# A gated delta rule on one core: another order in four loop bodies, the state's decay on VectorE, projection weights in two loads

**Profiler page.** How to read it: one execution, slowest core, us unless ns; L and a number is a source line. 1 busy time by engine, 2 the same in 40 slices (tenths; PEclk the granted TensorE clock), 3 DMA queues, 4 the chain that set the end, 5 groups by cost and what they waited for, 6 DMA issues and landing times. The chain is left out here.

```text
span 3639.4 us, 129802 instructions
## 1 busy us (share of the span) xinstructions
PE 3025.3 (83%) x52554; PEld 2553.6 (70%) x52554; DVE 2484.2 (68%) x4838; ACT 2149.0 (59%) x6299; POOL 1677.6 (46%) x2628
## 2 busy tenths in 40 slices
PE   3888888888888888888889888888888888894592
PEld 2777777777777777777777777777777777773271
DVE  5766777667767767676677767776777776776624
ACT  3666666666666666666666666666666666663011
POOL 3544444445444445444445544554454454442163
PEclk7999999999999989999999999999999999996655
DMA  2121111112121112111121212121112111120385
GB/s 60 37 38 37 38 35 37 37 31 43 32 44 35 38 36 43 31 37 40 28 49 32 43 30 46 35 43 31 43 36 38 38 30 43 32 45 6 87 199 158
DMA packets 131930, 165.62 MB, mean 46 GB/s; under 512 B 18388, under 2 KB 123188, under 8 KB 130740
## 3 DMA queue, kind: packets, MB, share of 16 engines
q1 hardware_dynamic: 125656, 148.35, 17.7%
q0 software_dynamic: 5632, 8.26, 1.3%
HBM read 138.39 MB, written 18.15 MB: 43 GB/s over the span
## 5 line engine op out<-in xcount | busy, mean ns | idle before, releaser
L1127 POOL TENSOR_TENSOR rn<-ssq,pow_half 128x4 f32<-128x4 f32 x130 | 155.3, 1194 | 1509.1 <-DVE ssq L980 1509.1
L532 PE MATMUL bank<-xT,w_proj 128*128 (+1 forms) x2096 | 606.9, 416 | 138.4 <-issue 114.6
L953 DVE SCALAR_TENSOR_TENSOR conv<-raw,conv_w_kq,conv 128x256 f32<-128x256 f32 x786 | 639.9, 854 | 7.1 <-ACT conv L809 4.2
L1005 DVE TENSOR_TENSOR plus_one<-rounds,ident_half 128x256 f32<-128x256 f32 x776 | 430.4, 568 | 283.4 <-ACT rounds L854 283.4
L623 PE MATMUL pair_bank<-rounds,plus_one 64*64 64x64 f32 x10336 | 299.2, 229 | 276.4 <-DVE plus_one L1005 276.4
L532 PEld LDWEIGHTS bank<-xT,w_proj 128*128 128x128 f32 x2096 | 384.4, 204 | 195.1 <-issue 144.5
L854 ACT COPY rounds<-pair_bank 128x384 f32<-128x384 f32 x1036 | 441.4, 479 | 81.5 <-PE pair_bank L623 81.5
L623 PEld LDWEIGHTS pair_bank<-rounds,plus_one 64*64 64x64 f32 x10336 | 238.0, 141 | 324.4 <-issue 324.4
L623 PE MATMUL pair_bank<-rounds 64*64 64x64 f32 x18640 | 457.0, 233 | 2.9 <-DVE plus_one L1005 2.9
L623 PEld LDWEIGHTS pair_bank<-rounds 64*64 64x64 f32 x18640 | 380.5, 145 | 46.4 <-issue 46.4
L800 ACT COPY raw<-bank 128x512 f32<-128x512 f32 x262 | 153.8, 587 | 364.2 <-PE bank L532 364.1
(11 more groups left out here) (284 smaller groups left out, 6967.9 us busy)
## 6 DMA issues: line engine op xcount, KB each, us to landing
g_blk<-g_rows SPq DMA_DIRECT2D x264, 192.0 KB, 3.7
e_blk<-e_rows SPq DMA_DIRECT2D x260, 128.0 KB, 4.2
w_gate_up<-in_w_gate_up SPq DMA_DIRECT2D x64, 192.0 KB, 3.5
w_proj<-in_w_proj SPq DMA_DIRECT2D x17, 512.0 KB, 4.2
table<-zeros_wide SPq DMA_DIRECT2D x32, 264.0 KB, 5.2
part<-table SPq DMA_DIRECT2D x16, 512.0 KB, 8.8
w_down<-in_w_down SPq DMA_DIRECT2D x32, 192.0 KB, 4.4
w_z<-in_w_proj SPq DMA_DIRECT2D x17, 256.0 KB, 3.9
```

The source lines that it names most:

```text
L532: mm = te.matmul(bank[bk][:, place * 2 * BLK:(place + 1) * 2 * BLK], w, x, start=(kt == 0), stop=(kt == KT - 1))
L953: v_.scalar_tensor_tensor(out=conv[:, 2 * i + t], in0=raw[:, 2 * i + t, :, w:w + BLK], scalar=conv_w[i][:, t, w:w + 1], in1=conv[:, 2 * i ...
L1005: mm = v_.tensor_tensor(plus_one[:, v].rearrange("p b u x -> p (b u) x"), rounds[:, v, (i - 1) % 2, :, :, L_].rearrange("p b u x -> p (b u ...
L1127: g.tensor_tensor(rn[:].rearrange("p w b -> p (w b)"), ssq[:].rearrange("p w b -> p (w b)"), k.pow_half[:, 0:2 * B], ALU.pow).then_inc(s[" ...
```

**Old kernel.**

| what | value |
|---|---|
| time, median of 3 runs | 3647.54 us (3617.42 to 3648.33) |
| the profiled execution | 3641.09 us, span 3639.4 us |
| TensorE (PE) busy | 3025.3 us, 83% |
| VectorE (DVE) busy | 2484.2 us, 68% |
| ScalarE (ACT) busy | 2149.0 us, 59% |
| GpSimd (POOL) busy | 1677.6 us, 46% |
| granted TensorE clock, mean | 0.891 |

**Task.**

```python
B, S, HID = (2, 1024, 256); NK, NV, DK, DV = (16, 32, 128, 128)
A = -(einsum('bhnid,bhnjd->bhnij', k_beta, kc) * decay) * strict
Tm = solve_triangular(eye - A, eye, lower=True, unit_diagonal=True)
u = einsum('bhnij,bhnjv->bhniv', Tm, v_beta)
kcd = einsum('bhnij,bhnjd->bhnid', Tm, k_beta * exp(gc)[..., None])
def step(St, inp):
    attn = einsum('bhid,bhjd->bhij', q_i, k_i) * dec_i
    v_new = u_i - einsum('bhid,bhdv->bhiv', kcd_i, St)
    inter = einsum('bhid,bhdv->bhiv', q_i * exp(g_i)[..., None], St)
    out_i = inter + einsum('bhij,bhjv->bhiv', attn, v_new)
    St_new = St * exp(g_last)[..., None, None] + einsum('bhid,bhiv->bhdv', k_i * exp(g_last - g_i)[..., None], v_new)
    return (St_new, out_i)
```

**Modification.** VectorE's update multiplies the state by its decay and adds the new part in four instructions that read PSUM; GpSimd's `decay_state` and its buffer are gone. All four bodies list their pieces in another order: three rounds of the inverse for n+1 (4 to 6) and three for n+2 (1 to 3) in one step of TensorE, the sums of squares for n+3 instead of n+2, the values and the corner of the inverse in other places. `turn_u` now always signals and has its own wait. The projection weights lie in two tiles, for k and q, and for v, that are loaded apart. The block of decays `e_blk` is asked for one block ahead, not two. In the four bodies the diff shows the new lines only, since the old ones stand above.

```diff
@@ -480,16 +484,14 @@
...
-            sp.wait_ge(s["qg_ready"], 1)
-            load_e(0, 1)
-                    sp.wait_ge(s["qg_ready"], n + 2)
-                    load_e(*ahead(2))
+                    sp.wait_ge(s["qg_ready"], n + 1)
+                    load_e(*ahead(1))
...
+                        sp.wait_ge(s["projected_kq"], n + 4)
+                        load_projection(pair + 1, 0)
                         sp.wait_ge(s["conv_steps_kq"], 6 * n + 24)
                         load_conv_w(pair + 1, 0)
                         sp.wait_ge(s["projected_v"], n + 4)
-                        load_projection(pair + 1)
+                        load_projection(pair + 1, 1)
                     if rr == NB - 2:
                         sp.wait_ge(s["projected_z"], n + 2)
                         load_w_z(pair + 1)
...
+                pe.wait_ge(s["w_v_in"], 16 * (m // NB) + 16)
                 wait(pe, "ssq_out", m)
                 project(m, V_, 1, 0)
 
...
+                this = in_register(pe, m + 1)
+                ready()
+                pe.wait_ge(s["l_ready"], this)
                 for b in range(B):
                     for u in range(2):
                         for d in range(2):
                             h = u_half(d)
                             mm = te.matmul(turned_out[h, b, u], rounds[h, v, 0, b, u, L_], k.ident[h, h], start=True, stop=True)
-                if at_start(m):
-                    mm.then_inc(s["u_turned"], 1)
+                mm.then_inc(s["u_turned"], 1)
 
             def a_round(m, v, i):
 
 
                 w = (i - 1) % 2
+                if i == 1 and at_start(m):
+                    pe.wait_ge(s["u_out"], 1)
+                    pe.wait_ge(s["one_1"], 1)
 
                 def product(out, left, right):
                     def one(b, u, d):
...
-                if i < 6:
+                if i < 5:
                     mm.then_inc(s[f"round_{i}"], 1)
 
             def cross(m, v):
...
                     mm.then_inc(s["y_projected"], 1)
 
             def body(n, j):
+                m0, m1, m2, m3 = (n + by for by in range(4))
                 has0, has1, has2 = (begun(n, by) for by in range(3))
+                q0, q1, q2, q3 = ((j + by) % 4 for by in range(4))
+                v0, v1, v2, v3 = ((j + by) % 2 for by in range(4))
                 project_k(m3)
                 if has1:
                     turn(m1, q1, v1, 0)
+                if has0:
+                    values(m0, v0)
+                if has1:
+                    ones_added(m1, 4)
+                    a_round(m1, v1, 4)
                 project_q(m3)
                 if has2:
                     gram(m2, q2)
                 if has0:
+                    read_queries(m0, v0)
+                if has1:
+                    ones_added(m1, 5)
+                    a_round(m1, v1, 5)
+                if has2:
+                    turn_u(m2, v2)
+                if has0:
+                    attend(m0, q0)
+                if has1:
+                    turn(m1, q1, v1, 1)
+                    ones_added(m1, 6)
+                    a_round(m1, v1, 6)
+                if has2:
+                    a_round(m2, v2, 1)
                 if has1:
                     project_z0(m1)
+                project_v0(m3)
+                if has1:
                     project_z1(m1)
                 if has0:
+                    grow(m0, v0)
                 if has1:
+                    ones_added(m2, 2)
+                    cross(m1, v1)
                 if has2:
+                    if at_start(m2):
+                        ones_added(m2, 2)
+                    a_round(m2, v2, 2)
                 if has0:
+                    turn_core(m0)
                 project_v1(m3)
                 if has1:
+                    read_keys(m1, q1)
+                    ones_added(m2, 3)
+                    corner(m1)
                 if has2:
+                    if at_start(m2):
+                        ones_added(m2, 3)
+                    a_round(m2, v2, 3)
                 if has0:
+                    project_out(m0, 0)
+                sum_squares(m3)
                 if has0:
+                    project_out(m0, 1)
 
             pe.wait_ge(s["started"], 1)
             pe.wait_ge(s["zeros_ready"], 2)
...
-                if at_start(m):
-                    act.wait_ge(s["u_turned"], 1)
-                else:
-                    act.wait_ge(s["round_5"], m)
+                act.wait_ge(s["u_turned"], m + 1)
                 mm = a.copy(rounds[:, v, 0, :, :, U_], turned_out)
                 if isinstance(m, int):
                     mm.then_inc(s["u_out"], 1)
 
             def take_round(m, v, i):
-                act.wait_ge(s[f"round_{i}"], m + 1)
+                if i < 5:
+                    act.wait_ge(s[f"round_{i}"], m + 1)
+                else:
+                    act.wait_ge(s["u_turned"], m + 2)
                 for b in range(B):
                     if i < 5:
                         mm = a.copy(rounds[:, v, i % 2, b, :, U_:PROD + 1], rounds_out[:, b])
...
-            def take_diagonal(m, v):
+            def take_diagonal(m, v, d):
 
                 act.wait_ge(s["round_1"], m + 2)
-                for h in (u_half(1), u_half(0)):
-                    a.copy(inv[h, v, :, :, h].rearrange("p u b x -> p b u x"), tail_out[h])
+                h = u_half(d)
+                a.copy(inv[h, v, :, :, h].rearrange("p u b x -> p b u x"), tail_out[h])
 
             def take_corner(m, v):
 
...
+                m0, m1, m2, m3 = (n + by for by in range(4))
                 has0, has1, has2 = (begun(n, by) for by in range(3))
+                q0, q1, q2, q3 = ((rr + by) % 4 for by in range(4))
+                v0, v1, v2, v3 = ((rr + by) % 2 for by in range(4))
+                if has1:
+                    token_major(m1, q1, v1, 0)
+                if has0:
+                    take_values(m0)
+                if has1:
+                    take_round(m1, v1, 4)
                 take_raw(m3, 0)
                 if has2:
+                    tanh_conv(m2, 1)
                 if rr == NB - 3:
                     act.wait_ge(s["conv_w_kq_in"], 16 * (pair + 2))
                 first_tap(m3, 0)
                 if has2:
+                    take_u(m2, v2)
                 if has1:
                     take_round(m1, v1, 5)
+                if has0:
+                    core_squares(m0)
+                if has1:
+                    take_diagonal(m1, v1, 1)
+                    take_diagonal(m1, v1, 0)
                 if has2:
+                    take_round(m2, v2, 1)
                 if has1:
+                    token_major(m1, q1, v1, 1)
+                if has0:
+                    core_scaled(m0)
                 tanh_conv(m3, 0)
                 if has1:
                     take_cross(m1)
                 if has2:
+                    take_round(m2, v2, 2)
+                decays(m3)
+                if has1:
+                    tanh_z(m1)
+                square_kq(m3, q3)
+                take_raw(m3, 1)
+                if has1:
+                    take_corner(m1, v1)
+                if has2:
+                    take_round(m2, v2, 3)
                 if rr == NB - 3:
                     act.wait_ge(s["conv_w_v_in"], 16 * (pair + 2))
                 first_tap(m3, 1)
...
-            def update(m, reset):
-                dve.wait_ge(s["s_decayed"], m + 1)
+            def update(m, v, reset):
                 dve.wait_ge(s["grown"], m + 1)
-                flat = lambda t: t[:].rearrange("p b u d -> p (b u d)")
                 if reset:
                     v_.memset(state[:], 0.0).then_inc(s["s_updated"], 1)
                 else:
-                    v_.tensor_tensor(flat(state), bank[6][:], flat(state_d), ALU.add).then_inc(s["s_updated"], 1)
+                    for b in range(B):
+                        for u in range(2):
+                            mm = v_.scalar_tensor_tensor(out=state[:, b, u], in0=state[:, b, u], scalar=s_dec[:, v, b, u:u + 1],
+                                                         in1=by_unit(6)[:, b, u], op0=ALU.mult, op1=ALU.add)
+                    mm.then_inc(s["s_updated"], 1)
 
             def gate(m, v):
                 dve.wait_ge(s["core_turned"], m + 1)
...
+                m0, m1, m2, m3 = (n + by for by in range(4))
                 has0, has1, has2 = (begun(n, by) for by in range(3))
+                q0, q1, q2, q3 = ((rr + by) % 4 for by in range(4))
+                v0, v1, v2, v3 = ((rr + by) % 2 for by in range(4))
                 if has2:
                     convolve(m2, 1, 3)
                 if has1:
                     add_one(m1, v1, 5)
                 if has2:
+                    make_l(m2, v2)
+                convolve(m3, 0, 1)
+                if has2:
+                    add_one(m2, v2, 1)
                 if has1:
                     add_one(m1, v1, 6)
+                if has2:
+                    silu_v(m2, v2)
```

(107 more changed lines are left out.)

82 lines of the change are left out of this document (removed).

**Outcome.** The edit saved 12.5% of the run time.

The changed kernel takes 3185.92 us (median of 10 runs, 3177.25 to 3193.60) against 3642.97 us (10 runs, 3617.42 to 3672.28): a ratio of 0.8754, 95% interval 0.8734 to 0.8774. That is 457 us less. The forecast was 3448 us, in a range of 3370 to 3570.

The account below looks back on a forecast made before the run. The prediction took TensorE to bound the loop, busy 2677 of 3100 us. Shorter round waits, 1.55 us a step over 128 steps, made 198 us less: 3448 us, range 3370 to 3570.

Parts of the forecast that it names:

- TensorE bounds the loop: In the loop from 250 to 3350 us, TensorE is the limit, busy 2677 of 3100 us; VectorE is next with 2187.
- The round waits: TensorE's waits for VectorE's plus_one in rounds of the inverse: 2.16 us a step, of which 1.2 to 1.9 would go.
- the loop's end would stay: End of TensorE's loop, once in four steps: 3.99 us with only issue seen, 1.0 us a step, expected to remain.
- The sum: Whole kernel: 1.55 us x 128 steps = 198 us less, more or less by new waits, giving 3448 us.
- The update: VectorE's state update grows from 0.68 to an estimated 1.1 us, with over 7 us a step free on VectorE.
- The split weight load: Loading the projection weights in two parts removes at most a microsecond in a head pair, 16 in all.
- The strongest way to the other side: Closest hand-overs of the new order each wait about 1.2 us, two or three times a step: 3755 us; slower, chance 0.06.

**Why the forecast had the direction right and the size too small.**

The kernel became 457 us faster, 3643 to 3186 us. It was forecast at 3448 us, 198 us less, below half of what came. The main cause of the gain is that TensorE no longer stands still waiting for VectorE in the inverse's rounds: this gave 2.00 of the 3.6 us by which a step got shorter. Its clock no longer falls behind such waits, another 0.9 us, and the gap at the end of its loop is gone, 0.74 us.

- That TensorE bounds the loop was right. It was busy 86% of the loop before and 96% after.
- The round waits were taken at 2.16 us a step, with 1.2 to 1.9 us expected to go. The traces show 2.12 us before and 0.12 after. The term was too small by 0.45 us a step, about 58 us, because the new order leaves nearly nothing of the wait. Its source was not seen: VectorE was late because GpSimd's operations of 1.5 to 1.9 us on SBUF held its taps, the multiply-adds of the convolution (854 ns where 478 is the free time), and the plus_one of round 6, the addition between two rounds (1.48 us where 0.42 is). With those GpSimd operations cut to an eighth or less and VectorE untouched, no round waited and the kernel took 3257 us. With the plus_one alone put ahead of the third tap it took 3372 us. Beside both, the kernel before took 3490 to 3503 us in its quicker runs and 3607 to 3640 us in the others. In the new order the largest GpSimd operations run mostly beside VectorE's reads of PSUM, and the taps take 0.47 to 0.48 us; one plus_one a step is still held to 0.93 us, where TensorE doesn't wait for it.
- That the loop's end would stay was the step that failed in kind. The gap of 3.2 to 4.2 us in every fourth step, in which the profile shows nothing that TensorE waits for, gave way to a stop of 1.6 to 2.1 us in every eighth: 0.98 to 0.24 us a step, 0.74 x 128 = 95 us. That this gap is the jump's and not a necessity is shown by TensorE's loop of eight steps in place of four: with nothing else changed the kernel went from 3666 to 3522 us, and the gap was at most 0.5 us at any jump. The gap is a wait for code: in the kernel before a 16 KB instruction packet lies in each one, and TensorE goes on 1.9 to 2.2 us behind its end, however long the gap. The changed kernel and the eight-step loop have 26 such packets in eight steps instead of 28, and the eight-step loop has none in what is left of the gap at its jumps. The Trainium skill, "Runtime: NRT & Kernel Launch", section "Instruction fetch mechanics", has a taken branch stall for a fetch of the target's code unless it is already at hand. The trace of the four-step loop before agrees, with a gap of 3.7 us on average. Why the target's code was at hand in time in the changed kernel and in the eight-step loop is open: output projections put last in the old order cut the gap to 1.6 us, but short matmuls put last in the new one left it at 0.63 us, so what stands right ahead of the jump doesn't settle it. How the body's code falls into the 16 KB packets was not tried.
- The sum had no term for the clock, though the clock of 0.82 at the loop's end was cited. That is the largest miss: TensorE's busy time fell by 0.9 us a step, some 115 us, with the same matmuls. In the kernel before, the 4 us behind a round's wait of 2.27 us had a granted clock of 0.58, and such steps were 24.0 us long against 22.3 us for one without it. With the eight-step loop, where only the waits for round 6 are left, every one of the 55 slow stretches stands at such a wait; with the plus_one moved, where only the gaps are left at full length, all 17 slow stretches stand at gaps. By mean clocks of 0.93 and 0.99 the clock gave back some 1.5 us a step, an estimate, and the new order's matmuls, 0.6 us a step longer at equal clock, left 0.9 us of it.
- How large the miss is depends on the kernel before. Where it took 3412 us, the new orders with the decay on GpSimd took 3171 us, 241 us less, which is near the 198 us forecast; the changed kernel took 3186 us in both places where it ran. The clock alone doesn't explain 3412 us, by an estimate: outside its 128 steps the kernel before takes some 480 us (3643 - 128 x 24.74 is 476), which leaves 22.9 us a step there; with 3.1 us of idle time the matmuls would have had 19.8 us, and they took 20.3 us at a clock of 1.00. So its waits were probably shorter there too; no trace shows which.
- The update was forecast at 1.1 us and off the path, and was 1.12 us and off the path. With the decay back on GpSimd the kernel was no slower, 3171 us against 3186 us elsewhere, so this part of the change brings nothing that shows.
- The split weight load was given at most 16 us. The waits for `w_proj` were 1.8 us in 65 steps, 4 us in all, and are gone.
- The strongest way to the other side, hand-overs of 1.2 us two or three times a step, did not come: the only one left stands at round 6, with at most 0.2 us. The risk was real, since the changed kernel with round 3 put behind the output projections took 3330 us.

The terms: 2.00 + 0.74 + 0.9 = 3.6 us a step, 466 us over 128 steps by the unrounded step times, against 457 us measured; by subtraction the changed kernel takes 9 us more outside the steps, which was not looked into. The forecast had 1.55 us of it, all in the first term. (Its own sum, 3647 - 198, gives 3449 and not 3448 us.)

**What to carry to other kernels.**

When an engine waits for VectorE, compare the durations of equal instructions first: where one form takes 854 ns in one place and 478 in another, look at what GpSimd runs in that stretch, and put its reads of SBUF beside VectorE's reads of PSUM. A repeated TensorE wait is to be priced with the slow clock behind it, here 2.27 us of wait and 1.7 us of clock, and the end of a loop is to be priced as something that can go: where the engine waits there for "issue" alone, look for an instruction packet in the gap, and try a loop twice as long.

**What the runs showed of the hardware that was not expected.**

- Behind waits of 2.27 us the granted clock was 0.58 to 0.61 over the next 4 us in most steps, and not in all of them; the same kernel had a mean clock of 0.89 to 0.92 on different chips and took 3409 to 3689 us, while the changed kernel, without such waits, stayed within 3177 to 3194 us in two places.
- A jump of TensorE's loop cost 4.5 us with four steps in the loop and nearly nothing with eight, or with four in the new order. Where it cost, an instruction packet of 16 KB lay at the jump, and the first matmul came 1.9 to 2.2 us behind its end in all 51 gaps of three kernels: the one before, the one with the plus_one moved, and the one with the output projections last.
- A held VectorE operation ends 0.28 us behind the GpSimd operation that held it, whatever its own length of 0.42 or 0.48 us; so it was with `qg` for each of the 33 held plus_ones from 1000 to 1400 us, 14 in the kernel before and 19 in the changed one.
